# Causal masks in attention: from a TensorE product to the VectorE pass that finds the row maxima

**Profiler page.** How to read it: one execution, slowest core, us unless ns; L and a number is a source line. 1 busy time by engine, 2 the same in 40 slices (tenths; PEclk the granted TensorE clock), 3 DMA queues, 4 the chain that set the end, 5 groups by cost and what they waited for, 6 DMA issues and landing times. The chain is left out here.

```text
span 2762.5 us, 47188 instructions
## 1 busy us (share of the span) xinstructions
PE 2645.2 (96%) x15460; PEld 2404.3 (87%) x15460; DVE 2151.4 (78%) x5550; ACT 934.7 (34%) x2560; POOL 883.2 (32%) x1944
## 2 busy tenths in 40 slices
PE   6999999999994999999999999998899999999998
PEld 5999999999993888888888888887799999999997
DVE  5888888888875777777777777776788888888887
ACT  3111101111003766666767666665311110111010
POOL 3332333233220333343434343433432332323321
PEclk8999999999997999999999999999899999999999
DMA  6000000000002433333333333334300000000000
GB/s 183 1 1 1 1 1 1 1 1 1 1 1 86 87 77 87 77 87 77 87 77 87 77 87 77 87 77 91 108 1 9 9 1 9 9 1 9 9 9 8
DMA packets 378739, 117.37 MB, mean 42 GB/s; under 512 B 338560, under 2 KB 377472, under 8 KB 378496
## 3 DMA queue, kind: packets, MB, share of 16 engines
q1 hardware_dynamic: 378496, 114.36, 17.7%
HBM read 26.24 MB, written 4.19 MB: 11 GB/s over the span
## 5 line engine op out<-in xcount | busy, mean ns | idle before, releaser
L444 PE MATMUL ffn_ring<-ffn_mix_weights,ffn_yT 128*128 128x384 f32 x6144 | 1248.2, 345 | 16.0 <-DVE ffn_mix_weights L672 8.4
L444 PEld LDWEIGHTS ffn_ring<-ffn_mix_weights,ffn_yT 128*128 128x128 f32 x6144 | 1085.8, 191 | 60.4 <-issue 8.5
L611 DVE SCALAR_TENSOR_TENSOR ffn_mix_sums<-ffn_ring,ffn_w,ffn_mix_sums 128x384 f32<-128x384 f32 x896 | 550.4, 615 | 243.8 <-PE ffn_ring L444 224.3
L1481 POOL CAST attn_probsT<-attn_turned 128x1024 fp32r<-128x1024 f16 (+3 forms) x512 | 347.9, 721 | 594.5 <-DVE attn_probs L1343 592.1
L495 PE MATMUL ffn_ring<-ffn_out_weights,ffn_avT 128*128 128x512 f32 x1536 | 440.5, 398 | 3.3 <-POOL ffn_avT L903 3.3
L1196 PE MATMUL attn_scores<-attn_kT,attn_qT 128*128 128x256 f32 (+2 forms) x1536 | 324.4, 338 | 20.3 <-ACT attn_exponentials L1417 17.9
L1417 ACT ACTIVATE attn_exponentials<-attn_scores,attn_score_neg_max 128x512 f32<-128x512 f32 (+3 forms) x512 | 268.2, 528 | 164.1 <-DVE attn_score_neg_max L1327 163.1
L1327 DVE TENSOR_REDUCE attn_score_neg_max<-attn_scores 128x1 f32<-128x512 f32 (+3 forms) x512 | 246.5, 485 | 82.0 <-PE attn_scores L1231 73.7
L495 PEld LDWEIGHTS ffn_ring<-ffn_out_weights,ffn_avT 128*128 128x128 f32 x1536 | 283.1, 189 | 29.2 <-POOL ffn_avT L903 4.6
L1196 PEld LDWEIGHTS attn_scores<-attn_kT,attn_qT 128*128 128x128 f32 x1536 | 243.7, 191 | 41.6 <-ACT attn_exponentials L1417 21.2
L1196 PE MATMUL attn_ctx<-attn_probsT,attn_v 128*128 128x256 f32 (+2 forms) x1536 | 269.0, 324 | 0.0
(11 more groups left out here) (134 smaller groups left out, 2720.8 us busy)
## 6 DMA issues: line engine op xcount, KB each, us to landing
ffn_mix_stage<-in_L_ffn_q_proj_dram SPq DMA_DIRECT2D x32, 128.0 KB, 2.6
ffn_mix_stage<-in_L_ffn_k_proj_dram SPq DMA_DIRECT2D x32, 128.0 KB, 2.6
ffn_mix_stage<-in_L_ffn_v_proj_dram SPq DMA_DIRECT2D x32, 128.0 KB, 3.0
ffn_out_stage<-in_L_ffn_o_proj_dram SPq DMA_DIRECT2D x16, 256.0 KB, 3.2
attn_turned<-attn_probs SPq DMA_TRANSPOSE x256, 3.4
out_dram<-x SPq DMA_DIRECT2D x8, 512.0 KB, 3.0
x<-in_L_attn_x_dram SPq DMA_DIRECT2D x7, 512.0 KB, 7.8
attn_weight_stage<-in_L_attn_w_q_dram SPq DMA_DIRECT2D x4, 512.0 KB, 8.0
```

Of the source, the lines that this page charges most:

```text
L444: last = pe.matmul(bank[:, 0:QKV], yT[:, t % 2, h, k * P:(k + 1) * P], wm[:, e, wh, k], start=(n == 0), stop=(n == 3 * CK - 1))
L611: dve.scalar_tensor_tensor(into, bank[:, 0:QKV], w[:, t, e:e + 1], into, ALU.mult, ALU.add).then_inc(mix_done, 1)
L1481: pool.tensor_copy(cast(i), landed(n, i).rearrange("p (j h q) -> p j h q", h=HL, q=P)).then_inc(t_cast, 1)
```

**Starting point.**

| what | value |
|---|---|
| median of 3 runs | 2766.25 us (2765.52 to 2767.22) |
| profiled execution, its own time | 2764.28 us |
| its span in the profile | 2762.5 us |
| row maxima, first to last start | 886.2 to 1910.8 us |
| busy in 1000 to 1200 us (in attention) | TensorE 196.18, VectorE 148.87, ScalarE 135.75, GpSimd 69.78 us |
| TensorE's granted clock there | 1.00 |
| mean of a row maximum, all widths | 485 ns (x512) |

**Computes.**

```python
q = einsum('bsh,he->bse', x, w_q).reshape(b, sq, GROUPS, HPG, KVC)     # 16 heads of 128
k, v = split(einsum('bsh,he->bse', x, w_kv), 2)                        # 4 groups of 128
scores = einsum('bqgpd,bkgd->bgqpk', q, k) * SCALE
scores = where(arange(sq)[:, None] >= arange(sk)[None, :], scores, -inf)
probs = softmax(scores, axis=-1)
ctx = einsum('bgqpk,bkgd->bqgpd', probs, v)
return einsum('bse,eh->bsh', ctx, w_dense)
```

**Modification.** The mask product goes. VectorE's maximum becomes one tensor_tensor_reduce for each tile: it adds a bf16 row of zeros whose last 128 columns hold the causal triangle, writes the negated sum to the SBUF tile of the exponentials, and takes the minimum of what it writes, which is the negated row maximum. ScalarE's exponential then reads and writes that SBUF tile, with scale -1. A score bank is free once this VectorE pass is done. The wait for the former head's probabilities moves from ScalarE to VectorE. The constants of the first part give up their SBUF after that part.

```diff
+        causal = sb("causal_row", [P, SEQ], BF16)
@@ scores, TensorE
-                reach(pe, e_done, done_of(n, QT - 1) if i == 0 else done_of(n - 1, 0 if i == QT - 1 else i))
+                reach(pe, s_max, done_of(n, QT - 1) if i == 0 else done_of(n - 1, 0 if i == QT - 1 else i))
                 width = max(i + 1, 2) * P
                 product(scores_bank(i)[:, 0:width], lambda a: qT[:, h % 2, a, i * P:(i + 1) * P],
-                        lambda c: kT[:, h // PER, c, 0:width], True, False)
-                pe.matmul(scores_bank(i)[:, i * P:(i + 1) * P], m.ident_bf[:], m.mask[:], start=False, stop=True,
-                          skip_group_check=True).then_inc(s_ready, 1)
+                        lambda c: kT[:, h // PER, c, 0:width], True, True).then_inc(s_ready, 1)
@@ score_max, VectorE
                 dve.wait_ge(s_ready, QT * n + turn_of(i) + 1)
-                dve.tensor_reduce(s_bias[:, h % 2, i:i + 1], scores_bank(i)[:, 0:(i + 1) * P], AX.X, ALU.max,
-                                  negate=True).then_inc(s_max, 1)
+                if n == 0:
+                    dve.wait_ge(causal_done, 2)
+
+                reach(dve, p_lo, done_of(n - 1, i))
+                settle(dve)
+                at, width = PROB_AT[i], (i + 1) * P
+                dve.tensor_tensor_reduce(expo[:, at:at + width], scores_bank(i)[:, 0:width], causal[:, SEQ - width:],
+                                         -1.0, BIGGEST, ALU.add, ALU.min,
+                                         s_bias[:, h % 2, i:i + 1]).then_inc(s_max, 1)
@@ exponential, ScalarE
                 act.wait_ge(s_max, done_of(n, i))
-
-                reach(act, p_lo, done_of(n - 1, i))
                 at, width = PROB_AT[i], (i + 1) * P
-                act.activation(expo[:, at:at + width], scores_bank(i)[:, 0:width], ACT.Exp, bias=s_bias[:, h % 2, i:i + 1],
-                               accum_out=p_sum[:, h % 2, i:i + 1]).then_inc(e_done, 1)
+                act.activation(expo[:, at:at + width], expo[:, at:at + width], ACT.Exp, bias=s_bias[:, h % 2, i:i + 1],
+                               scale=-1.0, accum_out=p_sum[:, h % 2, i:i + 1]).then_inc(e_done, 1)
@@ GpSimd, once
+            pool.memset(causal[:], 0.0).then_inc(causal_done, 1)
+            pool.wait_ge(causal_done, 1)
+            pool.affine_select(out=causal[:, SEQ - P:], in_=causal[:, SEQ - P:], compare_op=ALU.is_ge, fill=MASKED, base=0,
+                               pattern=[[-1, P]], channel_multiplier=1).then_inc(causal_done, 1)
@@ program
-        const = Constants(nc, ctx, m)
-        ffn(nc, m, "ffn1", const, ...)
+        with ExitStack() as first:
+            const = Constants(nc, first, m)
+            ffn(nc, m, "ffn1", const, ...)
```

More of the change, by code:

```diff
@@ L35 @@
 MASKED = -1e30
+BIGGEST = 3e38
 QKV = 3 * H
@@ L1109, in attention @@
         stats_done, mv_done, var_done, rstd_done, z_done = sem("stats"), sem("mv"), sem("var_eps"), sem("rstd"), sem("z")
-        zeroed = sem("zeroed")
+        zeroed, causal_done = sem("zeroed"), sem("causal")
         pj_ready, pj_hi, pj_lo = sem("pj_ready"), sem("pj_hi"), sem("pj_lo")
@@ L1520, in program @@
         m.w_hi, m.w_lo, m.w_lo_pool = [ctx.enter_context(nc.semaphore(n)) for n in ("w_hi", "w_lo", "w_lo_pool")]
-        const = Constants(nc, ctx, m)
-        ffn(nc, m, "ffn1", const, sim_matrix, gates, q_proj, k_proj, v_proj, o_proj, x_in, None if len(parts) > 1 else out)
+        with ExitStack() as first:
+            const = Constants(nc, first, m)
+            ffn(nc, m, "ffn1", const, sim_matrix, gates, q_proj, k_proj, v_proj, o_proj, x_in,
+                None if len(parts) > 1 else out)
         if "attn" in parts:
```

**Estimate beforehand.** TensorE was taken to bound attention, busy 196 of 200 us. Masks 39 us plus early bank release 13 us made 52 us gross; less 4 us for the VectorE and ScalarE loop, 48 us net: 2718 us, range 2700 to 2748.

**Outcome.** New time over old: 0.9836, so faster.

The changed kernel takes 2721.49 us (median of 4 runs, 2718.27 to 2725.31) against 2766.39 us beside it: 44.9 us less, ratio 0.9836 with a 95% interval of 0.9821 to 0.9852. Its profiled execution took 2719.64 us.

What follows compares the result with a forecast made beforehand.

Steps and rivals of the forecast that it cites:

- the size of the mask: TensorE's score products in attention: four mask products were put at 0.31 us a head, 39 us over 128 heads.
- a loop of maxima, exponentials and splits over VectorE and ScalarE: Successive heads in attention: little slack in heads with only the q projection; 4 us taken back from the gain.
- The early release: Score banks in attention: VectorE's pass frees them before the exponential starts; 13 us counted of TensorE's 17.9 us idle.
- The fused pass: VectorE's row maximum in attention: 684 ns at 512 columns, about what the present maximum takes.
- The read of the accumulated minimum: VectorE after each fused pass: probably a read of its own, 200 ns as on ScalarE; four add 0.8 us.
- VectorE's busy time per head: Attention: from 6.0 us to 6.8 in a slot shrinking to about 7.65 us, still under TensorE.
- The other side: VectorE's fused pass at half rate: 8.7 us a head, ending near 2850 us; slower by over 0.2% had chance 0.13.

**Why the prediction was right on the total, and wrong on the mask's price.**

**Outcome.** 2721.5 us measured, 2718 forecast, in a range of 2700 to 2748. The main cause is the one forecast: TensorE bounds attention in most heads, and the four mask products of each head left its queue. With the mask products alone taken from the old kernel, it ran in 2725.6 us against 2765.9, 40.3 us less, where the whole change brought 44.9 us. The remainder is a balance of two smaller parts, 12.9 us for the early release of the score banks and 8.8 us against it for the fused VectorE pass with what belongs to it. The gains depend on their order: with those two parts in place the masks were worth 33.6 us (2755.1 us with the mask products put back into the changed kernel).

**Step that failed: the size of the mask.** The prediction priced the four masks at 0.31 us a head, by setting the time of the score stages (2.23 us) against context products of the same widths (1.92 us), and took 128 times that, 39 us. The score stages did shrink to 1.92 us. But the projection and the output product behind a mask also became shorter, by 0.08 and 0.09 us, and an undisturbed head fell from 7.16 to 6.64 us: the term was 0.52 us, not 0.31. (The 0.04 us left over come from the head that was read: its score stages took 2.23 us, where the undisturbed one here has 2.27.) The comparison ended where the next product's record starts, and part of a mask's price lies in that next record: the six projection products behind a mask have a record of 1.65 us, and 1.56 without it. Taken from one context product to the next, the price would have been whole.

**Step that was missing: how much of it arrives.** 0.52 us over 128 heads is 66 us, and the masks alone brought 40. The forecast let every head have its full share, less 4 us for a loop of maxima, exponentials and splits over VectorE and ScalarE. In fact the heads at the border of two items and the one at the end of the next item's layer norm didn't follow TensorE at all. In the changed kernel the stretches in which the scores of heads 12, 14, 15 and 0 of an item are made take 7.36, 8.68, 8.27 and 9.53 us; with the mask products put back they take 7.43, 8.62, 8.30 and 9.50. A price that was too low and a yield that was taken as full cancelled, which is why 39 stands so close to 40. That is luck, and so the close total is luck too.

**Where the rest went.** After the change TensorE waited 12.5 us for VectorE's split of the q projection, which was 0.2 us before. With ScalarE making the high half of that projection one exponential earlier, the kernel took 2703.7 us, 16 to 18 us less than the changed one, and these waits fell to 2.6 us. With the layer norm of later items left out it took 2710.4 us, 10 to 11 us less, and the stretch of head 12 fell from 7.36 to 6.64 us. So what held single heads was the order of ScalarE's queue and VectorE's extra work, though VectorE is busy for only 156 of 200 us on the mean (1000 to 1200 us). The two gains overlap in the stretches of heads 10 and 11, so they can't be added.

**The early release.** Forecast as 13 us, taken from 17.9 us of waits for exponentials. With the bank freed late again the changed kernel took 2734.4 us, 12.9 us more. The size is right, but the old wait wasn't a fixed sum to be cut from: with the masks gone and the release late, it was 25.3 us with the plain maximum and 29.5 us with the fused pass, presumably because a TensorE with less work comes to the bank sooner. Of the 17.9 us waited before, 16.3 us lay in the stretches of heads 3, 12 and 15, and there the release paid: they take 8.20, 7.36 and 8.27 us, and 8.77, 7.84 and 9.02 with the late release. Those are heads in which the missing masks brought little, so the two parts of the change for the most part shortened different heads.

**The fused pass.** The pass itself came out as forecast, 684 ns at 512 columns. The read of the accumulated minimum takes 83 ns, not 200, and VectorE's next instruction starts within a hundredth of a microsecond of the read's start, so that it hardly lengthens the queue. VectorE's busy time per head stayed near 6.0 us (an estimate from 156.37 of 200 us and a mean step of 7.69 us), where the forecast had 6.8. What the forecast left out is on ScalarE: the exponential of 512 columns takes 726 ns from SBUF where it took 688 from PSUM, and the four of a head together 2.23 us instead of 2.11. With a late release the fused pass and these exponentials cost 8.8 us (2734.4 us against 2725.6), where 4 us were taken back for the loop; the two were not run apart, nor was the wait that moved from ScalarE to VectorE, so that the longer exponentials are the cause is not shown. The Trainium skill, "VectorE: DVE Perf Modes", section "The TRN2 errata", gives ScalarE a fixed 224 cycles from SBUF and 172 from PSUM; 52 cycles at its 1.2 GHz would be an estimate of 43 ns. The trace has 38, 37, 23 and 22 ns at 512, 384, 256 and 128 columns: near it for the wide ones, about half of it for the narrow ones.

**The other side.** The strongest case against the change was a fused pass at half the rate, with an end near 2850 us. The mean of the four widths, 486 ns against 485 for the plain maximum, rules it out.

**What to carry to other kernels.**

Price a product that leaves a queue over a whole repeat, from one stage's start to the same stage's next start in a repeat without waits, and not over the stages next to it. Then go through the repeats one by one, at borders and where side work falls, and count the saving only in those in which that engine's queue is the limit; here 8 of the 16 steps of an item carried four fifths of it. When work leaves the busiest engine, look at the order in the queues of the others next: moving one ScalarE instruction by one place was worth 16 to 18 us here, more than the early release.

**What the runs showed of the hardware.**

- A bf16 product of 128x128 between fp32 products cost TensorE 0.13 us (0.51 us for four), and a second one behind it 0.06 us (0.24 us for four), both at a granted clock of 1.00, the 2.4 GHz level. The record of either is 0.22 to 0.23 us long, so it tells neither. The Trainium skill, "TensorE: Matmul & The Clock Gate", section "Back-to-back issue gap", gives 134 cycles for 128 columns as the gap of a single product, about 56 ns at 2.4 GHz, and about 81 ns in a stream of weight loads and products: the second product, which has a weight load of its own, comes near the lower figure, and the first takes more than either.
- Reading VectorE's accumulator took 83 ns and overlapped the next instruction; ScalarE's read took 188 to 200 ns. The pass that adds a bf16 row, writes 512 columns and keeps a minimum took 684 ns, no more than the plain maximum from PSUM (682 ns).
